# The front of a fused four-layer kernel: split first products, transposed openings of sums, a reordered style chain

## Chip, cores and metric

The kernel runs on one core of one Trainium2 chip. The metric is the device time in microseconds (us) from start to end of one execution. Before the change the median of 3 runs is 145.27 us (145.03 to 145.5).

## What is computed

The input x is 8 samples of 128 tokens of 128 features; three integers and two angles per sample steer four layers. Cut to what matters:

```python
# layer 0, per sample, c = condition (0, 1, 2)
nr  = gelu(x @ w1_nr + b1_nr) @ w2_nr + b2_nr
tsr = gelu(x @ w1_tsr + b1_tsr) @ w2_tsr + b2_tsr
h   = gelu(gelu(x @ w1_sr + b1_sr) @ w2_sr + b2_sr)       # w1_sr is 128 x 256
sr  = h @ w3_sr + b3_sr
x1  = layernorm(x + where(c == 0, nr, where(c == 1, tsr, sr))) * gamma + beta
# layer 1
h   = layernorm(x1) * ln_g + ln_b
h   = (h - mean over tokens) / sqrt(variance over tokens + 1e-8)
sty = relu((relu(emb[subject] @ hyp_w1 + .) @ hyp_w2 + .) @ sty_w1 + .) @ sty_w2 + .
h   = h * (softplus(sty[:128]) + 1e-8) + sty[128:]
g   = the two best of softmax(h @ router), over their sum  # 8 experts
x2  = x1 + sum_e g_e * (relu(h @ exp_w1[e] + .) @ exp_w2[e] + .)   # 128 -> 512 -> 128
# layer 2: down to 32, gelu, an expert chosen by an integer, up to 128, residual, layernorm
# layer 3: a rotation of pairs of features by two angles
```

## The kernel before

Each engine has its own program in a fixed order, written out by hand; semaphores tie them together. The first part, the front, treats the samples in three portions, `FRONT = ((0, 2), (2, 4), (4, 8))`: portion 0 is samples 0 and 1, portion 1 samples 2 and 3, portion 2 samples 4 to 7, "the second half" of x. After it come the expert products of layer 1, in 18 slots of an expert and two or four samples, which take most of the time, and the last two layers.

In the front TensorE (PE) makes for each portion four `first` products (line 1131: x by the two halves of w1_sr, w1_nr and w1_tsr; plain fp32) into memory banks of their own, ScalarE (ACT) puts a Gelu on each (line 531), and `second` (line 1139) is the product with w2_sr, for which the first two Gelus must be done (`l0_act`). `branch_parts` (lines 1149 to 1152) builds, for each sample, the sum x + out in a bank: it opens with a product of xb (x with the chosen bias added) by the identity, and adds the products of the Gelus with weights that are zeroed for the branches not chosen. xb comes from `biased` (line 714), the masked weights `w2m` from `masked` (line 721, 128 x 384 per sample), both on VectorE (DVE); `branch_rest` (line 1162) adds the third branch and closes the sum.

DVE makes the layernorms from bn_stats (line 771): `first_stats`, `first_rows`, `second_rows`, `second_stats`, `normed`; PE turns the rows to features (`to_features`, line 1195), `turned_stats` takes the statistics over tokens, and `style_factors` makes a factor and a term for each feature (`mulT`, `addT`), which ACT applies (`styled`, line 557). DVE then casts the result to the split kind (`hsh`, line 856) and takes the rest (`hsl`, line 858). Every inverse root is a power on GpSimd (POOL, `inverse_root`, line 472); GpSimd's queue holds them in the order of use, and they are all it has in the front but two small transfers. A chain of DVE operations that depend on one another goes through `link`, which waits for the operation before.

The expert products use the split kind `float32r`: a matrix is held as a high part (a cast) and a low part (the difference), and a product is three passes, high by high, low by high, high by low, where a plain fp32 product is one instruction pair of higher cost. For expert e `first_high(e)` on ACT (line 539) and `first_low(e)` on DVE (line 757) split the weights.

The style chain runs beside: `subjects` on DVE (lines 727 to 731) makes a one-hot matrix of the subject, PE makes five small products (`style_product(0)` to `(3)`, line 1173, and `style_last`, lines 1178 and 1179), each followed by a `style_step` on DVE. `style_rows` (lines 747 to 752) ends in `gabs`, ACT makes Exp and Ln of it (lines 618 and 620), with table loads of its own around (`bring_in`, line 523), and `style_sums` puts gamma together.

PE's order in the front is portion 0 whole, portion 1 with the style products between, `to_features(0)`, the four `first` of portion 2, `second(2)`, and then the first eight `hidden` (expert products). ACT has ten Gelus, a table load for Exp, `first_high(0)`, Exp, Ln, a table load for Gelu, then the Gelus of portion 2. SP's queue issues the transfers: the weights and x in the order of use, then the expert weights.

Of the kernel before, what the change touches and what calls it, by code (L numbers as in the profile page):

```python
# [13 lines left out]
P = 128  # L14
NB = 8
# [98 lines left out]
def build(nc, x_feat, cols, ints, angles, w_l0, w_small, rows, w1, w2, consts, out):  # L114
    ctx = ExitStack()
    with ctx:
# [47 lines left out]
        gneg = sb("gneg", [P, NB])  # L164
# [4 lines left out]
        gsum = sb("gsum", [P, NB])  # L169
        style_g = sb("style_g", [P, NB])  # L170
        style_b = sb("style_b", [P, NB])
        style_z = sb("style_z", [P, NB])
# [3 lines left out]
        xb = sb("xb", [P, NB, T])  # L176
        sid0 = sb("sid0", [S, NB])
# [56 lines left out]
        mean_h = sb("mean_h", [P, NB])  # L234
        dev_h = sb("dev_h", [P, NB])
        dev_g = sb("dev_g", [P, NB])
# [29 lines left out]

        gs = [slice(g * G, (g + 1) * G) for g in range(NG)]
# [27 lines left out]
        expo_set = sem("expo_set")  # L295
        msk_ready = sem("msk_ready")
# [163 lines left out]
        def _(pool):  # L460
# [31 lines left out]

            inverse_root(n1, 0, 2)
# [21 lines left out]
        def _(act):  # L515
# [97 lines left out]
            for f, n in L0_ORDER[0:10]:  # L613
                gelu(f, n)
            bring_in(ACT.Exp)
            first_high(0)
# [64 lines left out]
        def _(dve):  # L681
# [42 lines left out]
            def subjects():  # L724

                dve.wait_ge(ld_int, 16)
                link(V.tensor_scalar(sid0[:], intb[0:S, 1, :], 0.0, float(S), ALU.is_lt, ALU.mult))
                link(V.tensor_tensor(sid1[:], sid0[:], intb[0:S, 1, :], ALU.add))
                link(V.tensor_scalar(sid2[:], sid1[:], 0.0, float(S - 1), ALU.max, ALU.min))
                dve.wait_ge(ld_col, 16)  # L730
                V.tensor_scalar(onehot_s[:], sid2[:], col(C_IOTA, S), None, ALU.is_equal).then_inc(style_v, 1)

# [11 lines left out]
            def style_rows():  # L744
# [3 lines left out]
                link(V.tensor_scalar(gpre[:], bank[STYLE_BANK][:, 0:NB], col(C_SBG), None, ALU.add))  # L748
                V.tensor_scalar(gmax[:], gpre[:], 0.0, None, ALU.max)
                V.tensor_tensor(lng2[:], col(C_LNG), col(C_LNG), ALU.mult)  # L750
                link(V.tensor_scalar(gneg[:], gpre[:], -1.0, None, ALU.mult))
                V.tensor_tensor(gabs[:], gpre[:], gneg[:], ALU.max).then_inc(style_pre, 1)
# [65 lines left out]
            def turned_stats(f):  # L818

                dve.wait_ge(zT_mm, f + 1)  # L820
                stats(turned_part, n3, *FRONT[f])
                root = variance(n3, *FRONT[f], TOK_EPS, lng2[:])
                for i in range(2):
                    link(shift(i, f))
                return root
# [289 lines left out]
        def _(pe):  # L1115
# [26 lines left out]
            def branch_parts(f, between=lambda: None):  # L1142
# [4 lines left out]
                for b in range(lo, hi):  # L1147
# [5 lines left out]
                    if b == lo:  # L1153
                        between()
# [304 lines left out]
```

## Time and profile before

| | |
|---|---|
| median of 3 runs | 145.27 us (145.03 to 145.5) |
| the profiled execution | 145.65 us, span 143.8 us |
| PE busy | 135.7 us, 94% |
| PE weight loads | 103.2 us, 72% (beside the products) |
| ACT busy | 96.9 us, 67% |
| DVE busy | 92.8 us, 64% |
| GpSimd busy | 25.9 us, 18% |
| granted clock of PE | 0.992 of full speed over the span |

The span is the time between the first and the last recorded instruction; the execution has 1.85 us around it. PE's share says that it is the engine to look at, and that the gaps are few. In the rows below "idle before" is the time that the engine sat idle ahead of the group, and the name behind the arrow is what ended it. "PEld" is the load of PE's stationary operand, which runs beside products and waits for the same semaphores. A plain fp32 product shows as two entries, so a count of x8 is four products.

### The profile page before, as it was taken

What the parts mean: (1) busy time and instruction counts of PE and PEld (TensorE: products, weight loads), DVE (VectorE), ACT (ScalarE), POOL (GpSimd) and SP (SyncE); (2) the same over time, 40 slices, a digit from 0 to 9 for tenths busy, and PEclk for the clock granted to TensorE, in tenths of its full rate; (3) what the DMA queues carried; (4) which work ended last, traced back from release to release, by engine and by line L of the source; (5) the groups of instructions that cost most, each with busy time, mean ns of one, the idle gap of its engine ahead of it and who ended that gap; (6) DMA issues with size and microseconds to landing.
All of it is one profiled execution on the core that took longest, in us unless ns stands there. A gap on an engine that the chain in (4) does not pass through costs nothing.

```text
span 143.8 us, 2169 instructions
## 1 busy us (share of the span) xinstructions
PE 135.7 (94%) x662; PEld 103.2 (72%) x662; DVE 92.8 (64%) x313; ACT 96.9 (67%) x180; POOL 25.9 (18%) x40
## 2 busy tenths in 40 slices
PE   6969999999999999999999999999999999999950
PEld 6857845999988656465667777887888588997540
DVE  0096898965997117379877997592665624934673
ACT  4352799972829906957799999999989763555010
POOL 4001211210023205012255021120220002220110
PEclk9999999999999999999999999999999999999996
DMA  4999950000006800440865347945345103350011
GB/s 112 220 343 440 431 242 5 0 0 0 5 17 250 170 9 0 75 73 0 177 190 93 65 161 289 308 89 106 79 82 97 36 0 67 79 138 15 0 36 36
DMA packets 7195, 16.30 MB, mean 113 GB/s; under 512 B 968, under 2 KB 2176, under 8 KB 6800
## 3 DMA queue, kind: packets, MB, share of 16 engines
q1 hardware_dynamic: 4816, 12.07, 24.1%
q0 software_dynamic: 1936, 3.43, 14.8%
q10 hardware_dynamic: 432, 0.67, 1.3%
q8 instruction: 5, 0.08, 0.2%
q14 instruction: 6, 0.05, 0.1%
HBM read 12.18 MB, written 0.57 MB: 89 GB/s over the span
## 4 chain that ended last, share of the span: by engine, by line
PE 73%; issue 9%; DVE 7%; DMA 5%; POOL 3%; ACT 1%; SPq 1%; DVEq 0%; POOLq 0%; ACTq 0%
PE bank L1268 12%; PE bank L1242 9%; PE bank L1246 8%; PE bank L1243 8%; PE bank L1259 5%; DMA xf<-x_feat 5%; PE bank L1261 5%; PE bank L1260 5%; PE bank L1131 4%; POOL n_inv L472 2%; PE bank L1139 2%; PE bank L1272 2%; PE bank L1280 2%; PE bank L1287 2%; PE bank L1223 1%
## 5 line engine op out<-in xcount | busy, mean ns | idle before, releaser
L597 ACT ACTIVATE w2m<-bank,wsm 128x512 f32<-128x512 f32 (+1 forms) x60 | 35.1, 609 | 10.4 <-PE bank L1246 9.5
L1242 PE MATMUL bank<-hsh,w1h 128*128 128x512 f32 (+1 forms) x80 | 35.0, 438 | 0.3 <-DVE hsh L856 0.3
L1246 PE MATMUL bank<-hsl,w1h 128*128 128x512 f32 (+1 forms) x80 | 28.0, 350 | 0.0
L1243 PE MATMUL bank<-hsh,w1l 128*128 128x512 f32 (+1 forms) x80 | 27.9, 348 | 0.0
L1268 PE MATMUL bank<-w2m,w2raw 128*128 128x256 f32 (+1 forms) x72 | 24.3, 451 | 0.0
L949 DVE TENSOR_TENSOR hidl<-w2m,hidh 128x1024 fp32r<-128x1024 f32 x12 | 14.7, 1224 | 14.3 <-ACT hidh L601 14.3
L601 ACT ACTIVATE hidh<-bank,wsm 128x512 fp32r<-128x512 f32 x32 | 22.2, 693 | 0.0
L472 POOL TENSOR_TENSOR n_inv<-n_v,expo 128x2 f32<-128x2 f32 (+1 forms) x12 | 10.1, 841 | 58.1 <-DVE n_v L780 58.1
L1242 PEld LDWEIGHTS bank<-hsh,w1h 128*128 128x128 f32 x80 | 15.0, 188 | 6.4 <-issue 3.7
L1243 PEld LDWEIGHTS bank<-hsh,w1l 128*128 128x128 f32 x80 | 15.1, 189 | 4.2 <-issue 2.4
L1246 PEld LDWEIGHTS bank<-hsl,w1h 128*128 128x128 f32 x80 | 15.0, 188 | 2.5 <-DVE hsl L858 0.4
L597 ACT ACTIVATE hid_more<-bank,wsm 128x512 f32<-128x512 f32 (+1 forms) x20 | 11.5, 601 | 6.2 <-PE bank L1246 5.5
L1268 PEld LDWEIGHTS bank<-w2m,w2raw 128*128 128x128 f32 x72 | 12.7, 189 | 3.0 <-issue 1.4
L1259 PE MATMUL bank<-hidh,w2h 128*128 128x512 f32 x32 | 12.9, 403 | 0.0
L531 ACT ACTIVATE branch<-bank,colt 128x256 f32<-128x256 f32 (+1 forms) x15 | 7.7, 541 | 7.5 <-PE bank L1131 6.4
L771 DVE BATCH_NORM_STATS2 n_st<-bank 128x6 f32<-128x128 f32 x24 | 5.6, 287 | 11.0 <-PE bank L1195 7.1
L1261 PE MATMUL bank<-hidl,w2h 128*128 128x512 f32 x32 | 12.6, 395 | 0.0
L1260 PE MATMUL bank<-hidh,w2l 128*128 128x512 f32 x32 | 12.5, 391 | 0.0
L483 POOL DMA_DIRECT2D branch<-z x7 | 6.0, 861 | 32.7 <-DVE z L966 28.9
L1131 PE MATMUL bank<-xf,wl 128*128 128x256 f32 (+1 forms) x24 | 8.0, 462 | 1.2 <-DMA xf<-x_feat 1.1
L483 POOL DMA_DIRECT2D branch<-x x6 | 5.2, 859 | 17.9 <-DVE x L966 15.8
L1268 PE MATMUL bank<-hid_more,w2raw 128*128 128x256 f32 (+1 forms) x24 | 8.3, 449 | 0.0
(162 smaller groups left out, 208.6 us busy)
## 6 DMA issues: line engine op xcount, KB each, us to landing
xb<-gates_all SPq DMA_DIRECT2D x7, 256.0 KB, 3.8
cg<-gates_all SPq DMA_DIRECT2D x7, 256.0 KB, 4.1
branch<-z POOLq DMA_DIRECT2D x7, 256.0 KB, 4.5
w1raw<-w SPq DMA_DIRECT2D x1, 1536.0 KB, 11.0
w2raw<-w SPq DMA_DIRECT2D x1, 1536.0 KB, 14.1
branch<-x POOLq DMA_DIRECT2D x6, 256.0 KB, 4.0
rot<-rot_all SPq DMA_DIRECT2D x1, 1536.0 KB, 7.7
w1raw<-w SPq DMA_DIRECT2D x1, 512.0 KB, 8.5
```

The lines of the kernel that those rows point to most:

```text
L472: V.tensor_tensor(n.inv[:, lo:hi], n.v[:, lo:hi], expo[:, 0:hi - lo], ALU.pow).then_inc(inv_ready, 1)
L597: ins = A_(chunk(hid, n), src, ACT.Relu, bias=b)
L601: ins = A_(chunk(hidh, n), src, ACT.Relu, bias=b)
L949: V.tensor_tensor(hidl[u % NBUF][:], hid[u % NHID], hidh[u % NBUF][:].bitcast(F32), ALU.subtract).then_inc(hid_lo, 1)
L1131: M(o, wl0[:, n, :], xf[:, cols_of_tokens(*FRONT[f])], start=True, stop=True).then_inc(l0_mm, 1)
L1242: M(o, w1h[w][:, cs], high, start=True, stop=False)
L1243: M(o, w1l[w][:, cs], high, start=False, stop=False)
L1246: M(o, w1h[w][:, cs], low, start=False, stop=True).then_inc(hid_mm, 1)
L1259: M(o, w2h[e % NW][:, cs], chunk(hidh, n), start=first, stop=False)
L1260: M(o, w2l[e % NW][:, cs], chunk(hidh, n), start=False, stop=False)
L1261: M(o, w2h[e % NW][:, cs], chunk(hidl, n), start=False, stop=last).then_inc(hid_used, 1)
L1268: M(o, w2raw[:, e, cs], chunk(hid, n), start=first, stop=last).then_inc(hid_used, 1)
```

## The change

On GpSimd, ahead of the first inverse root, stand now `subjects` (moved from DVE, with a cast of the integers ahead, each step waiting for the one before) and `front_parts` twice: the high and low parts of the first four weight matrices and of the second half of x, each an operation over 128 x 512 (a copy to `float32r` and a subtraction). They are held in the buffers `hidh[0]` and `hidl[0]`, used by the experts only later. The `first` products of portion 2 are made of three passes from these parts, behind a wait for `front_lo`. `branch_parts` opens each sum with `is_transpose=True` in place of a plain product by the identity. PE's order changes: each style product comes one place earlier (`style_product(3)` now ahead of `second(1)`, `style_last` ahead of `branch_parts(1)`), `to_features(0)` goes behind two `first` of portion 2, and five spare products of the identity by itself stand ahead of `second(2)`. DVE's order follows, `first_low(0)` goes behind `style_sums`. On ACT `first_high(0)` goes from behind the table load for Exp to ahead of the last two Gelus of portion 1. `gabs` takes one operation where it took two, the factors three after the root, with no shifts before.

```diff
...
 hidh = [sb(f"hidh{i}", [P, 2 * GT], F32R) for i in range(NBUF)]
 hidl = [sb(f"hidl{i}", [P, 2 * GT], F32R) for i in range(NBUF)]
 gates01 = xb[:].rearrange("p b t -> p (b t)")
+
+front_high, front_low = hidh[0], hidl[0]
+wl0h, wl0l = (t[:, 0:4 * P] for t in (front_high, front_low))
+xfh, xfl = (t[:, 4 * P:] for t in (front_high, front_low))
 gs = [slice(g * G, (g + 1) * G) for g in range(NG)]
 half = [slice(h * GT, (h + 1) * GT) for h in range(NG)]
...
             entry = pool.value_load(domain[0:1, b:b + 1], min_val=0, max_val=ND + 1)
             V.tensor_copy(adapt_one[:, b, :], expert_of(adapt_w, entry)).then_inc(adapt_picked, 1)
+    def subjects():
+
+        pool.wait_ge(ld_int, 16)
+        V.tensor_copy(sidf[:], intb[0:S, 1, :]).then_inc(sid_ready, 1)
+        pool.wait_ge(sid_ready, 1)
+        V.tensor_scalar(sid0[:], sidf[:], 0.0, float(S), ALU.is_lt, ALU.mult).then_inc(sid_ready, 1)
+        pool.wait_ge(sid_ready, 2)
+        V.tensor_tensor(sid1[:], sid0[:], sidf[:], ALU.add).then_inc(sid_ready, 1)
+        pool.wait_ge(sid_ready, 3)
+        V.tensor_scalar(sid2[:], sid1[:], 0.0, float(S - 1), ALU.max, ALU.min).then_inc(sid_ready, 1)
+        pool.wait_ge(sid_ready, 4)
+        pool.wait_ge(ld_col, 16)
+        V.tensor_scalar(onehot_s[:], sid2[:], col(C_IOTA, S), None, ALU.is_equal).then_inc(style_v, 1)
+
+    def front_parts(h, low, raw, count):
+
+        V.tensor_copy(h, raw).then_inc(front_hi, 1)
+        pool.wait_ge(front_hi, count)
+        V.tensor_tensor(low, raw, h.bitcast(F32), ALU.subtract).then_inc(front_lo, 1)
+
+    subjects()
+    pool.wait_ge(ld_wl0a, 16)
+    front_parts(wl0h, wl0l, wl0[:, 0:4, :].rearrange("p n d -> p (n d)"), 1)
+    pool.wait_ge(ld_xf[2], 16)
+    front_parts(xfh, xfl, xf[:, half[1]], 2)
     inverse_root(n1, 0, 2)
     inverse_root(n2, 0, 2)
     inverse_root(n3, 0, 2)
...
     act.wait_ge(warm_set, 1)
     bring_in(ACT.Gelu)
     act.wait_ge(ld_col, 16)
-    for f, n in L0_ORDER[0:10]:
+    for f, n in L0_ORDER[0:8]:
         gelu(f, n)
+    first_high(0)
+    gelu(1, 3)
+    gelu(1, 4)
     bring_in(ACT.Exp)
-    first_high(0)
     act.wait_ge(style_pre, 1)
     A_(gexp[:], gabs[:], ACT.Exp, scale=-1.0).then_inc(style_exp, 1)
     act.wait_ge(style_exp, 1)
...
             V.tensor_tensor(w2m[:, b, :, :], wl0[:, 6:9, :], over_last(msk[:, b, :], D),
                             ALU.mult).then_inc(w2m_ready, 1)
-    def subjects():
-
-        dve.wait_ge(ld_int, 16)
-        link(V.tensor_scalar(sid0[:], intb[0:S, 1, :], 0.0, float(S), ALU.is_lt, ALU.mult))
-        link(V.tensor_tensor(sid1[:], sid0[:], intb[0:S, 1, :], ALU.add))
-        link(V.tensor_scalar(sid2[:], sid1[:], 0.0, float(S - 1), ALU.max, ALU.min))
-        dve.wait_ge(ld_col, 16)
-        V.tensor_scalar(onehot_s[:], sid2[:], col(C_IOTA, S), None, ALU.is_equal).then_inc(style_v, 1)
-
     def style_step(n, out_ap, parts, bias, relu):
         in_ap = bank[STYLE_BANK][0:parts, 0:NB]
...
         dve.wait_ge(style_mm, 5)
         V.tensor_scalar(style_b[:], bank[STYLE_BANK][:, NB:2 * NB], col(C_SBB), None, ALU.add)
         link(V.tensor_scalar(gpre[:], bank[STYLE_BANK][:, 0:NB], col(C_SBG), None, ALU.add))
+        V.scalar_tensor_tensor(gabs[:], gpre[:], -1.0, gpre[:], ALU.mult, ALU.max).then_inc(style_pre, 1)
         V.tensor_scalar(gmax[:], gpre[:], 0.0, None, ALU.max)
         V.tensor_tensor(lng2[:], col(C_LNG), col(C_LNG), ALU.mult)
-        link(V.tensor_scalar(gneg[:], gpre[:], -1.0, None, ALU.mult))
-        V.tensor_tensor(gabs[:], gpre[:], gneg[:], ALU.max).then_inc(style_pre, 1)
     def first_low(e):
...
         dve.wait_ge(zT_mm, f + 1)
         stats(turned_part, n3, *FRONT[f])
-        root = variance(n3, *FRONT[f], TOK_EPS, lng2[:])
-        for i in range(2):
-            link(shift(i, f))
-        return root
+        return variance(n3, *FRONT[f], TOK_EPS, lng2[:])
     def style_sums():
         dve.wait_ge(style_ln, 1)
-        link(V.tensor_tensor(gsum[:], gmax[:], gln[:], ALU.add))
-        link(V.tensor_scalar(style_g[:], gsum[:], TOK_EPS, None, ALU.add))
-        link(V.tensor_scalar(style_z[:], style_g[:], col(C_LNG), None, ALU.mult))
-
-    def shift(i, f):
+        link(V.scalar_tensor_tensor(style_g[:], gmax[:], TOK_EPS, gln[:], ALU.add, ALU.add))
+
+    def style_factors(f, root):
         m = slice(*FRONT[f])
-        if i == 0:
-            return V.tensor_scalar(mean_h[:, m], n3.mv[:, m, 0], col(C_LNG), col(C_LNB), ALU.mult, ALU.add)
-        if i == 1:
-            return V.tensor_scalar(dev_h[:, m], mean_h[:, m], -1.0, col(C_LNB), ALU.mult, ALU.add)
-        return V.tensor_tensor(dev_g[:, m], dev_h[:, m], style_g[:, m], ALU.mult)
-
-    def style_factors(f, root):
-
-        m = slice(*FRONT[f])
-        link(shift(2, f))
         dve.wait_ge(inv_ready, root)
-        V.tensor_tensor(mulT[:, m], n3.inv[:, m], style_z[:, m], ALU.mult)
-        link(V.tensor_tensor(tmpT[:, m], n3.inv[:, m], dev_g[:, m], ALU.mult))
-        V.tensor_tensor(addT[:, m], style_b[:, m], tmpT[:, m], ALU.add).then_inc(style_mul, 1)
+        link(V.scalar_tensor_tensor(mulT[:, m], style_g[:, m], col(C_LNG), n3.inv[:, m], ALU.mult, ALU.mult))
+        link(V.tensor_tensor(tmpT[:, m], n3.mv[:, m, 0], mulT[:, m], ALU.mult))
+        V.tensor_tensor(addT[:, m], style_b[:, m], tmpT[:, m], ALU.subtract).then_inc(style_mul, 1)
     def split_styled(f):
...
     branch_biases()
     biased(0, 2)
     masked(0, 2)
-    subjects()
+    style_step(1, seT[:], SE, None, False)
     biased(2, 4)
     masked(2, 4)
-    style_step(1, seT[:], SE, None, False)
+    style_step(2, hyp1[:], SH, col(C_HB1), True)
     q0 = first_stats(0)
-    style_step(2, hyp1[:], SH, col(C_HB1), True)
+    style_step(3, hyp2[:], SH, col(C_HB2), False)
     dve.wait_ge(ld_rows, 16)
     first_rows(0)
-    style_step(3, hyp2[:], SH, col(C_HB2), False)
+    style_step(4, sty1[:], SH // 2, col(C_SB1, SH // 2), True)
     second_rows(0, q0)
-    style_step(4, sty1[:], SH // 2, col(C_SB1, SH // 2), True)
     q0 = second_stats(0)
     style_rows()
     normed(0, q0)
-    first_low(0)
     q0 = turned_stats(0)
     style_sums()
+    first_low(0)
     style_factors(0, q0)
     q1 = first_stats(1)
     split_styled(0)
...
     def first(f, n):
         o = l0_bank(f, n)
-        M(o, wl0[:, n, :], xf[:, cols_of_tokens(*FRONT[f])], start=True, stop=True).then_inc(l0_mm, 1)
+        if f == 2:
+            w = slice(n * P, (n + 1) * P)
+            pe.wait_ge(front_lo, 2)
+            M(o, wl0h[:, w], xfh, start=True, stop=False)
+            M(o, wl0l[:, w], xfh, start=False, stop=False)
+            M(o, wl0h[:, w], xfl, start=False, stop=True).then_inc(l0_mm, 1)
+        else:
+            M(o, wl0[:, n, :], xf[:, cols_of_tokens(*FRONT[f])], start=True, stop=True).then_inc(l0_mm, 1)
     def second(f):
...
             ins = M(o, wl0[:, 4 + c, :], (h1a, h1b)[c][:, g, cols], start=(c == 0), stop=(c == 1))
         ins.then_inc(l0_mm, 1)
-    def branch_parts(f, between=lambda: None):
+    def branch_parts(f):
         lo, hi = FRONT[f]
         pe.wait_ge(xb_ready, f + 1)
         pe.wait_ge(l0_act, L0_ORDER.index((f, 3 if f < 2 else 4)) + 1)
         for b in range(lo, hi):
             g, t = within_half(b, b + 1)
-            M(y_part(b), xb[:, b, :], ident, start=(b == lo), stop=False)
+            M(y_part(b), xb[:, b, :], ident, start=(b == lo), stop=False, is_transpose=True)
             pe.wait_ge(w2m_ready, b + 1)
             M(y_part(b), hn[:, g, t], w2m[:, b, 0, :], start=False, stop=False)
             M(y_part(b), ht[:, g, t], w2m[:, b, 1, :], start=False, stop=False)
-            if b == lo:
-                between()
     def branch_rest(f):
...
     pe.wait_ge(ld_xf[1], 16)
     first(1, 0)
     first(1, 1)
+    pe.wait_ge(ld_style, 16)
+    style_product(0)
     pe.wait_ge(ld_cst, 16)
     branch_parts(0)
-    pe.wait_ge(ld_style, 16)
-    style_product(0)
+    style_product(1)
     branch_rest(0)
     first(1, 2)
-    style_product(1)
+    style_product(2)
     first(1, 3)
-    style_product(2)
+    style_product(3)
     second(1)
-    style_product(3)
-    branch_parts(1, style_last)
+    style_last()
+    branch_parts(1)
     branch_rest(1)
-    pe.wait_ge(ld_xf[2], 16)
-    to_features(0)
     first(2, 0)
     first(2, 1)
+    to_features(0)
     first(2, 2)
     first(2, 3)
+    pe.wait_ge(style_pre, 1)
+    spare_products(SPARE_BANK, 5, ident)
     second(2)
     for n in range(8):
         hidden(n)
```

## Rows read from the trace of the kernel before

**Rows 1.** Page, part 1: engine, busy us, share of the span, instructions.

```profile
PE 135.7 (94%) x662; PEld 103.2 (72%) x662; DVE 92.8 (64%) x313; ACT 96.9 (67%) x180; POOL 25.9 (18%) x40
```

**Rows 2.** Timeline, PE: start us, us, engine, line, op, names, count [idle before <-releaser].

```profile
9.25 1.13 PE L1131 MATMUL bank<-xf,wl 128*128 128x256 f32 x4 [1.10 <-DMA xf<-x_feat]
...
14.01 1.11 PE L1139 MATMUL bank<-branch,wl 128*128 128x256 f32 x4
...
18.59 3.60 PE L1131 MATMUL bank<-xf,wl 128*128 128x512 f32 x8
...
22.24 1.96 PE L1139 MATMUL bank<-branch,wl 128*128 128x512 f32 x4
```

**Rows 3.** Timeline, PE's weight loads, at the second product of the second half.

```profile
22.21 0.30 PEld L1139 LDWEIGHTS bank<-branch,wl 128*128 128x128 f32 x2 [0.85 <-ACT branch L531]
```

**Rows 4.** Timeline, ACT, front.

```profile
15.16 0.47 ACT L531 ACTIVATE branch<-bank,colt 128x256 f32<-128x256 f32 x1 [0.71 <-PE bank L1139]
...
17.06 0.61 ACT L539 ACTIVATE w1h<-w1raw 128x512 fp32r<-128x512 f32 x1
...
17.72 0.21 ACT L618 ACTIVATE gexp<-gabs 128x8 f32<-128x8 f32 x1
...
20.87 1.23 ACT L531 ACTIVATE branch<-bank,colt 128x512 f32<-128x512 f32 x2
```

**Rows 5.** Timeline, DVE, front.

```profile
6.81 0.32 DVE L699 TENSOR_SCALAR msk<-intb 128x8 f32<-128x8 int32 x3 [5.77 <-DMA intb<-ints]
...
9.29 0.15 DVE L727 TENSOR_SCALAR sid<-intb 32x8 f32<-32x8 int32 x1
...
10.00 0.46 DVE L714 TENSOR_SCALAR xb<-xf,l_b 128x128 f32<-128x128 f32 x2
...
11.96 0.16 DVE L740 COPY seT<-bank 64x8 f32<-64x8 f32 x1 [0.56 <-PE bank L1173]
...
12.60 0.50 DVE L771 BATCH_NORM_STATS2 n_st<-bank 128x6 f32<-128x128 f32 x2 [0.48 <-PE bank L1162]
...
17.52 0.17 DVE L752 TENSOR_TENSOR gabs<-gpre,gneg 128x8 f32<-128x8 f32 x1
```

**Rows 6.** Chain of waits: start us, us to the next step, what, count.

```profile
18.75 3.44 PE bank L1131 x8
...
27.02 0.44 PE bank L1201 x4
...
33.81 0.89 PE bank L1162 x8
...
59.40 0.23 PE bank L1243
```

**Rows 7.** Timeline, GpSimd (POOL), all of the span.

```profile
2.57 0.13 POOL L464 MEMSET expo<- 128x4 f32 x1
...
13.74 0.71 POOL L472 TENSOR_TENSOR n_inv<-n_v,expo 128x2 f32<-128x2 f32 x1 [11.05 <-DVE n_v L780]
...
69.14 0.20 POOL L491 COPY adapt_one<-wsm 33x33 f32 x1 [0.94 <-issue]
...
74.78 1.25 POOL L491 COPY adapt_one<-wsm 33x33 f32 x1 [0.83 <-issue]
```

**Rows 8.** Timeline, DVE, beside the last copy of GpSimd.

```profile
74.74 1.23 DVE L949 TENSOR_TENSOR hidl<-w2m,hidh 128x1024 fp32r<-128x1024 f32 x1 [1.06 <-ACT hidh L601]
```

**Rows 9.** Timeline, SP's queue, front.

```profile
2.59 0.44 SPq L407 DMA_DIRECT2D xf<-x_feat  x1
```

**Rows 10.** DMA view: transfer, queue, count, KB each, us to landing.

```profile
xf<-x_feat SPq DMA_DIRECT2D x1, 256.0 KB, 7.5
```

**Rows 11.** Timeline, DVE, factors of samples 2 and 3.

```profile
31.37 0.16 DVE L848 TENSOR_TENSOR mulT<-n_inv,style_z 128x2 f32<-128x2 f32 x1 [0.23 <-POOL n_inv L472]
...
31.71 1.02 DVE L721 TENSOR_TENSOR w2m<-wl,msk 128x384 f32<-128x384 f32 x2
```

**Rows 12.** Timeline, PE, first product with the second half's styled rows.

```profile
58.93 0.47 PE L1242 MATMUL bank<-hsh,w1h 128*128 128x512 f32 x1 [0.32 <-DVE hsh L856]
```

More of the change, by code:

```diff
@@ L163, in build @@
         gpre = sb("gpre", [P, NB])
-        gneg = sb("gneg", [P, NB])
         gmax = sb("gmax", [P, NB])
@@ L168, in build @@
         gln = sb("gln", [P, NB])
-        gsum = sb("gsum", [P, NB])
         style_g = sb("style_g", [P, NB])
         style_b = sb("style_b", [P, NB])
-        style_z = sb("style_z", [P, NB])
         lng2 = sb("lng2", [P, 1])
@@ L176, in build @@
         xb = sb("xb", [P, NB, T])
+        sidf = sb("sidf", [S, NB])
         sid0 = sb("sid0", [S, NB])
@@ L233, in build @@
         mulT = sb("mulT", [P, NB])
-        mean_h = sb("mean_h", [P, NB])
-        dev_h = sb("dev_h", [P, NB])
-        dev_g = sb("dev_g", [P, NB])
         tmpT = sb("tmpT", [P, NB])
@@ L295, in build @@
         expo_set = sem("expo_set")
+        sid_ready = sem("sid_ready")
+        front_hi = sem("front_hi")
+        front_lo = sem("front_lo")
         msk_ready = sem("msk_ready")
```

## The prediction

> **What bounds the kernel now.** I read the page's busy times first, then the front (0 to 24 us) engine by engine in the timeline, then the chain of waits, then the two later places that the change touches. TensorE (PE) is busy 94% of the span, ScalarE (ACT) and VectorE (DVE) two thirds, GpSimd (POOL) 18% [rows 1]. So a microsecond counts only if PE starts its later work earlier or has less of it.
>
> In the front PE is tied at both ends. It can't start the products of samples 2 and 3 before 9.25, when their transfer lands [rows 2]. The `second` product of samples 4 to 7 (line 1139) starts at 22.24, and its weight load at 22.21 was released by ACT's Gelu, not by PE's own work [rows 3]. ACT starts the two Gelus that it needs at 20.87; back from there lie a table load, the Ln, another table load and the Exp, which started at 17.72. Ahead of the Exp ACT made `first_high(0)`, from 17.06 on [rows 4]. The input of the Exp, gabs, was ready at 17.52 + 0.17 = 17.69 [rows 5]: the two ended together. That chain, and not PE's speed, sets 22.24.
>
> **The change part by part.**
>
> *`first_high(0)` goes ahead of the last Gelus.* ACT idles 0.71 before its Gelu at 15.16 [rows 4], so the moved copy (0.61) lies in idle time. The Exp can start at 17.06 instead of 17.72: 0.66 us, if gabs keeps up.
>
> *Products and style steps before `second(1)`.* A 128-column fp32 product costs PE 0.89 / 4 = 0.22, a transpose of that size 0.44 / 4 = 0.11 [rows 6]. `branch_parts(0)` opens two sums by transposes: 0.22 less. Ahead of `second(1)` PE now has one more style product, some 0.2. It also waits there for the third style step, which DVE makes after the sums' statistics. I work forward: 9.25, two products to 10.15, style 0 to 10.4, branch parts 1.1, style 1 0.3, rest 0.44, so the sums stand at 12.4 against 12.60 [rows 5]; statistics 0.9 and the step 0.2 give 13.5, style 3 0.25, and `second(1)` starts at 13.8 to 13.9 against 14.01 [rows 2]. I take 0.15 us. gabs: `style_last` ends at about 15.3, DVE has first rows, second rows and second statistics before it and comes to it at 15.95; two additions and the one operation that replaces gneg and the maximum (0.55) give 16.5, before ACT's 16.9. The term of the ACT chain is 0.66 + 0.15 = 0.8 us; its bounds are 0.66 and 0.95.
>
> *First products of samples 4 to 7 in three parts.* Now 3.44 / 4 = 0.86 each; a 512-column pass of the split kind takes 0.23 [rows 6], three 0.69, so 0.17 x 4 = 0.69 us less. It buys nothing: PE would be done at about 19.8, the spare products (5 x 0.22 = 1.1) take it to 20.9, and the Gelu that `second(2)` waits for ends at 21.3. What hides the gain also hides the spare products. If that wait were gone, the 0.69 and not the spare 1.1 would count, so at most nothing is to be had.
>
> *GpSimd's new work.* It starts with the integers at 6.81 [rows 5]. No row shows a 512-column elementwise operation of GpSimd. From the memset of 4 columns (0.13) and the copy of 33 (0.20) [rows 7] a column costs at most 2.4 ns, 1.3 us for 512; from below stands DVE's 1.23 / 1024 = 1.2 ns a column [rows 8], 0.6 us. I take the middle, 0.95: 3.8 us for the four, between 2.4 and 5.2. Five small operations of 0.2 with their waits give 8.1 for the subjects, well ahead of the 10.15 at which PE asks; the weights' two end at 10.1, when the second half of x lands (2.59 + 7.5 = 10.1, [rows 9, 10]), and the last at 12.2. Behind them in the queue is the first inverse root, which ran at 13.74 [rows 7] and will be asked for at about 13.3. PE asks for the parts at about 16.8. With the middle value this is hidden; with 5.2 the root is 0.3 late, still covered by DVE's first rows.
> The Trainium skill's GPSIMD Engine Reference, Performance versus the Vector engine, gives 4497 ns for a two-input addition of 2048 fp32 columns; by it a subtraction would be about 1.1 us, an estimate that no row here shows, and the term would stay nothing.
>
> *DVE loses the subjects*, 10.00 - 9.29 = 0.71 us [rows 5], and the shifts, and idles 0.56 and 0.48 before its steps at 11.96 and 12.60 [rows 5]. That is 1.75 us of slack before the first statistics; taken alone it moves nothing, as they wait for PE.
>
> *Transposes in `branch_parts(2)`.* Four save 4 x 0.11 = 0.45 on PE, in a stretch where PE is the bound. But the weights of samples 6 and 7 are masked by DVE only from 31.71 on, behind the factors [rows 11]. The new factors are three operations in a row after the root instead of two in step and one: 0.2 later, so 31.9. The masked pair takes 1.02, and sample 7 is ready at 32.95, where PE, without a wait, would ask at 32.75 and for sample 6 at 32.2 against 32.45. A stall of 0.25 remains: 0.2 us net, between 0 and 0.45.
>
> *Factors of samples 4 to 7.* The removed shifts lay beside GpSimd's root. The longer tail behind the root stands in the chain root, factors, styled rows, cast, PE, and PE waits there already (58.93, released by the cast) [rows 12]. This costs 0.2 us, between 0 and 0.25.
>
> **Sum.** 0.8 + 0.2 - 0.2 = 0.8 us. The profiled execution took 145.65 us (span 143.8), so 144.85; it stands 0.38 above the median of the runs, 145.27, and the change is carried over: 144.5 us. By the bounds of the terms the likeliest case reaches from 144.1 to 144.9. Both kernels are PE-bound after the front, and nothing anchored in absolute time lies behind it, so I let the gain run to the end.
>
> **Rivals.**
>
> *A, slower: the two engines block each other in both directions.* A GpSimd copy that takes 0.20 alone took 1.25 when it started at 74.78, within the 1.23 of a DVE subtraction with two SBUF inputs from 74.74 on [rows 7, 8]. So GpSimd waits for such an operation. If DVE likewise waits while GpSimd streams, its `biased` and `masked` between 8 and 12 us pay for the whole of GpSimd's 3.8 us. Less the slack of 1.75, the first statistics are 2.05 late; steps, `second(1)` and the Exp follow them, and 2.05 less the 0.66 makes 1.4 us slower, 146.7. It decides from 2.4 us of blocking on. As product 1 of the style chain and the casts from PSUM leave some of GpSimd's time harmless, I price it at half the way, 146.0. Against it: the small copies at 69 to 74 us cost DVE next to nothing, but they are short.
> The Trainium skill's SBUF — State Buffer, Who interferes with whom, calls the shared port pair an exclusive lock: a DVE operation with two SBUF inputs and a GpSimd operation that reads SBUF block whichever comes second. On GpSimd's side the trace agrees (1.25 against 0.20); DVE's side no row here shows, and by the rule this rival would be the forecast.
>
> *B, a smaller gain: only GpSimd waits.* Its four operations then wait for four `masked` (4 x 0.5 = 2.0) and end at 14.3; the root comes at 15.1 instead of 14.1, second rows 0.7 later, gabs at 17.25. The Exp is 0.4 later than in my case: 0.4 us of gain, 144.9.
>
> *C, a larger gain.* DVE masks samples 6 and 7 in time and the stall at 58.93 absorbs the longer factors: 0.8 + 0.45 = 1.25 us, 144.0.
>
> *D, nothing.* Another ACT or PE wait takes the place of the Exp, 145.3: PE waiting for style step 3 is the likeliest place.
>
> **Chances.** My case 0.40, A 0.27, B 0.20, C 0.08, D 0.05. The forecast is the likeliest case's, 144.5. The range is 143.9 to 146.1, which takes in C and the middle of A and leaves out A's far end. 0.3% (0.44 us) is about what can be told from no change here. Faster by more: 0.35 of my case, 0.08 of B, all of C: 0.51. Slower: 0.24 of A and a little of D, 0.26. Same: 0.23.
>
> **What would show it.** ACT's Exp at about 16.9 and the `second` product of samples 4 to 7 at about 21.4. GpSimd's four large operations near 0.95 us each and over by 12.5; DVE's `masked` at 0.55 each as before. If these stretch to 1 us and more, A is at work; if only GpSimd's do, B. A wait of PE before sample 6 in `branch_parts(2)` shows the 0.25. The forecast is wrong if the Exp doesn't move, whatever its cause.

## The result, and the profile after

The changed kernel takes 146.55 us (median of 12 runs, 146.03 to 147.37), the kernel before 145.23 (12 runs, 144.35 to 146.1). The ratio is 1.0083 with a 95% interval of 1.0063 to 1.0103: slower, by 0.9 to 1.5 us. The forecast was 144.5 with a range of 143.9 to 146.1, so it missed the sign and the range.

The profiled execution took 146.97 us with a span of 145.1, against 145.65 and 143.8. From its page, the busy times (engine, busy us, share, instructions) and the shares of the chain that ended last:

```profile
PE 135.6 (93%) x668; PEld 103.9 (72%) x668; DVE 93.1 (64%) x297; ACT 96.9 (67%) x180; POOL 31.8 (22%) x49
...
PE 67%; DVE 13%; issue 10%; DMA 4%; POOL 4%; ACT 1%; DVEq 0%; POOLq 0%; ACTq 0%
```

PE does as much as before [rows 1], on a span that is 1.3 us longer. What is new is DVE with 13% of the chain, where it had 7%. The loss is made in the front. GpSimd's timeline there (start us, us, engine, line, op, names, count, idle time before):

```profile
9.33 0.60 POOL L511 CAST hidh<-wl 128x512 fp32r<-128x512 f32 x1
10.01 1.46 POOL L513 TENSOR_TENSOR hidl<-wl,hidh 128x512 fp32r<-128x512 f32 x1
11.42 0.94 POOL L511 CAST hidh<-xf 128x512 fp32r<-128x512 f32 x1
12.44 1.32 POOL L513 TENSOR_TENSOR hidl<-xf,hidh 128x512 fp32r<-128x512 f32 x1
15.74 0.72 POOL L474 TENSOR_TENSOR n_inv<-n_v,expo 128x2 f32<-128x2 f32 x1 [1.99 <-DVE n_v L799]
```

and DVE's at the same time:

```profile
7.63 0.33 DVE L728 TENSOR_SCALAR msk<-intb 128x8 f32<-128x8 int32 x3 [6.60 <-DMA intb<-ints]
...
9.19 2.70 DVE L750 TENSOR_TENSOR w2m<-wl,msk 128x384 f32<-128x384 f32 x2
...
11.88 0.75 DVE L743 TENSOR_SCALAR xb<-xf,l_b 128x128 f32<-128x128 f32 x2
12.55 2.09 DVE L750 TENSOR_TENSOR w2m<-wl,msk 128x384 f32<-128x384 f32 x2
...
14.70 0.48 DVE L790 BATCH_NORM_STATS2 n_st<-bank 128x6 f32<-128x128 f32 x2
```

The rows of line 750 are the masked weights, two samples each. A pair took 1.02 and 1.01 us in the kernel before (line 721, at 8.35 and 10.39); here it took 2.70 beside the weights' cast and subtraction on GpSimd, and 2.09 beside the second subtraction. The xb pair at 11.88 took 0.75 in place of 0.46 [rows 5], beside the cast of x. These are 1.68 + 0.29 + 1.08 = 3.05 us by which DVE's own instructions were longer. The integers, with which DVE starts, also landed later in this execution, 7.63 against 6.81. Less the slack of 1.75 us that DVE had, this makes 3.05 + 0.82 - 1.75 = 2.12, and the first statistics start at 14.70 against 12.60 [rows 5], 2.10 later. So 0.82 of the sum is not the change's doing: in the traces of this case the integers land anywhere from 6.75 to 8.18, in old and new kernels alike. From there the delay goes on through ACT:

```profile
17.23 0.47 ACT L558 ACTIVATE branch<-bank,colt 128x256 f32<-128x256 f32 x1 [0.96 <-PE bank L1149]
...
19.12 0.19 ACT L647 ACTIVATE gexp<-gabs 128x8 f32<-128x8 f32 x1
...
22.25 1.23 ACT L558 ACTIVATE branch<-bank,colt 128x512 f32<-128x512 f32 x2
```

The last Gelu of samples 2 and 3 starts at 17.23 against 15.16. The moved `first_high` gives 0.66 back, so the Exp is 1.40 late and the Gelus of samples 4 to 7 (22.25 against 20.87) 1.38 [rows 4]. PE:

```profile
9.55 1.13 PE L1141 MATMUL bank<-xf,wl 128*128 128x256 f32 x4 [1.29 <-DMA xf<-x_feat]
...
14.83 0.39 PE L1181 MATMUL bank<-hyp,wsm 128*128 128x8 f32 x2 [0.79 <-DVE hyp L758]
...
16.06 1.13 PE L1149 MATMUL bank<-branch,wl 128*128 128x256 f32 x4
...
23.63 1.96 PE L1149 MATMUL bank<-branch,wl 128*128 128x512 f32 x4
```

PE waits 0.79 for style step 2 (line 758), `second(1)` starts 2.05 late and `second(2)` 1.39 late [rows 2]. Two rows from further on:

```profile
33.84 0.49 PE L1161 MATMUL bank<-w2m,branch 128*128 128x128 f32 x2
...
60.48 0.47 PE L1250 MATMUL bank<-hsh,w1h 128*128 128x512 f32 x1 [0.42 <-DVE hsh L860]
```

The first is the product behind the opening of sample 6. The opening starts at 33.50 and takes 0.11, so PE waits 0.23 for the masks of sample 6. The second shows the wait for the cast of the second half's styled rows, 0.42 against 0.32 [rows 12]. The chain of waits (start us, us to the next step, what, count) of the kernel before enters the front with the transfer of x:

```profile
1.65 7.55 DMA xf<-x_feat
```

In the changed kernel it reads:

```profile
1.29 6.32 DMA intb<-ints
8.79 0.48 DVE xb L743 x2
9.27 2.61 DVE w2m L750 x2
11.96 0.67 DVE xb L743 x2
12.63 2.01 DVE w2m L750 x2
16.13 1.06 PE bank L1149 x4
```

It now enters with the integers' transfer and runs through DVE's xb and masked weights, and then by way of PE and DVE to `second(1)` (16.13). DVE, which had 1.75 us of slack, has become what bounds the front.

### The profile page after: what moved, and what is told of

Same layout as the page of the kernel before. It is cut to its first block, busy times and chain, and to the rows that moved or that the text cites. A ratio compares the mean times of both kernels' runs of the same rounds, so it can differ in the third digit from the quotient of the medians.

```text
span 145.1 us, 2174 instructions
## 1 busy us (share of the span) xinstructions
PE 135.6 (93%) x668; PEld 103.9 (72%) x668; DVE 93.1 (64%) x297; ACT 96.9 (67%) x180; POOL 31.8 (22%) x49
## 4 chain that ended last, share of the span: by engine, by line
PE 67%; DVE 13%; issue 10%; DMA 4%; POOL 4%; ACT 1%; DVEq 0%; POOLq 0%; ACTq 0%
PE bank L1276 11%; PE bank L1250 9%; PE bank L1254 8%; PE bank L1251 8%; PE bank L1267 5%; PE bank L1268 5%; PE bank L1269 5%; DMA intb<-ints 4%; DVE w2m L750 4%; POOL n_inv L474 3%; PE bank L1149 2%; PE bank L1280 2%; PE bank L1288 2%; PE bank L1295 2%; DVE n_st L790 2%
## 5 line engine op out<-in xcount | busy, mean ns | idle before, releaser
L970 DVE SCALAR_TENSOR_TENSOR z<-bank,wsm,xb 128x512 f32<-128x512 f32 (+1 forms) x9 | 6.2, 686 | 3.0 <-PE bank L1276 3.0
## 6 DMA issues: line engine op xcount, KB each, us to landing
w2raw<-w SPq DMA_DIRECT2D x1, 1536.0 KB, 13.9
```

## The experiments

The experiments ran in three groups (e1 to e4, e5 to e8, e9 to e12), each group on one chip together with the kernel before, and all ratios are to it. Medians of different groups are compared by their ratios. PE starts its products of samples 2 and 3 at 8.2 to 9.6 us in most traces, with the landing of x's second part, and at 10.5 and 10.7 in e10 and e12 (below). So where I compare traces I count from that start.

**e1: the parts and spare products out** (of the changed kernel).

```diff
-pool.wait_ge(ld_wl0a, 16)
-front_parts(wl0h, wl0l, ...)
-pool.wait_ge(ld_xf[2], 16)
-front_parts(xfh, xfl, ...)
 ...
-pe.wait_ge(style_pre, 1)
-spare_products(SPARE_BANK, 5, ident)        # and first(2, n) plain fp32 again
```

> The changed kernel without its parts: GpSimd keeps only the subjects, the first products of samples 4 to 7 are plain fp32 again, the five spare products are gone; all else is the changed kernel. Theory P (VectorE waits for the shared port while GpSimd streams its four 128x512 operations, and that alone makes the change slower): the masked weights take 1.02 us a pair again instead of 2.70 and 2.09, the first statistics start by 12.6 us, the Exp at 16.9 to 17.2 instead of 19.12, and the time is 0.4 to 0.9 us below the kernel before (144.3 to 144.8). Theory Q (the order is at fault: TensorE waits for style step 3 ahead of the second product of samples 2 and 3, and the integers' landing now sets VectorE's start): the pairs take 1.02 but the Exp stays at 18.5 or later and the time is 0.5 us or more above the kernel before.

Measured: 144.92 us, ratio 0.9965 (0.9939 to 0.9991). Without the parts the kernel is 1.6 us faster than the changed one (146.55), more than the whole loss, and the rest of the change is a small gain, though 0.1 us above the range that I gave for it. DVE:

```profile
8.37 1.02 DVE L746 TENSOR_TENSOR w2m<-wl,msk 128x384 f32<-128x384 f32 x2
...
11.10 1.01 DVE L746 TENSOR_TENSOR w2m<-wl,msk 128x384 f32<-128x384 f32 x2
...
12.85 0.50 DVE L786 BATCH_NORM_STATS2 n_st<-bank 128x6 f32<-128x128 f32 x2 [0.41 <-PE bank L1161]
```

But theory Q was not empty. PE's weight loads, just ahead of `second(1)`, ACT's Exp, and `second(2)`:

```profile
14.01 0.19 PEld L1172 LDWEIGHTS bank<-hyp,wsm 128*64 128x64 f32 x2 [0.51 <-DVE hyp L758]
```

```profile
17.29 0.19 ACT L643 ACTIVATE gexp<-gabs 128x8 f32<-128x8 f32 x1
```

```profile
21.80 1.96 PE L1140 MATMUL bank<-branch,wl 128*128 128x512 f32 x4 [0.54 <-ACT branch L554]
```

PE waits 0.51 for style step 3, `second(1)` starts at 14.22, later than the 14.01 of before (PE starts the products of samples 2 and 3 at 9.25 in both), and the Exp at 17.29, where I had 16.9.

**e2: GpSimd's program of the change in the kernel before, the parts unread.**

```diff
+subjects(); front_parts(wl0h, wl0l, ..., 1); front_parts(xfh, xfl, ..., 2)   # on GpSimd, ahead of the first root
-subjects()                                                                   # on DVE
```

> The kernel before with GpSimd's program of the changed one: subjects and the four 128x512 operations run on GpSimd, but nobody reads the parts; TensorE, ScalarE and VectorE keep the old order, and the products stay plain fp32. Theory P: VectorE's masked weights stretch as in the changed kernel (a pair well over 1.5 us), the first statistics start at 14 us or later, and with no gain from the moved first_high the loss is the whole delay: 1.5 to 2.0 us above the kernel before (146.7 to 147.3). Theory Q: VectorE has 0.7 us less work and the old order, so the time is that of the kernel before within 0.3 us.

Measured: 147.72 us, ratio 1.0152 (1.0109 to 1.0194). DVE's masked pairs:

```profile
9.33 2.70 DVE L754 TENSOR_TENSOR w2m<-wl,msk 128x384 f32<-128x384 f32 x2
...
12.70 2.08 DVE L754 TENSOR_TENSOR w2m<-wl,msk 128x384 f32<-128x384 f32 x2
```

PE, ACT and DVE have the old order and the old products here, so order and split products are no cause of the stretch. DVE even has less work than in the kernel before. `second(2)` starts at 24.41 against 22.24, 2.17 late, which is the loss of 2.2 us (0.0152 of 145.3): nothing gives 0.66 back. The time is above the 147.3 at which my range ended; the integers landed at 7.77 here, 0.96 later than in the trace before.

**e3: GpSimd busy at the same place, but only writing** (on e2, the code simplified).

```diff
-V.tensor_copy(h, raw)
+V.memset(hidl[count][:, 0:512], 0.0)
-V.tensor_tensor(low, raw, h, ALU.subtract)
+V.memset(hidh[count][:], 0.0)
```

> As the kernel with unused parts, but GpSimd's four large operations only write: memsets of 512 and 1024 columns in place of the copy and the subtraction, twice. GpSimd is busy at the same place and reads nothing. If what blocks VectorE is GpSimd's reading beside VectorE's second SBUF input (theory P in its narrow form): the masked pairs take 1.02 us and the time is the kernel before's, 145.2, within 0.3 us. If any GpSimd operation blocks VectorE, or GpSimd's queue delays the first inverse root: pairs over 1.5 us, or a root later than 14.5 us, and 0.5 us or more above the kernel before. The xb operations (one SBUF input) may stretch in either case.

Measured: 145.44 us, ratio 1.0009 (0.9982 to 1.0036). GpSimd's first two memsets, then DVE:

```profile
9.17 0.52 POOL L517 MEMSET hidl<- 128x512 f32 x1
9.74 0.96 POOL L519 MEMSET hidh<- 128x1024 f32 x1
```

```profile
8.64 1.13 DVE L747 TENSOR_SCALAR xb<-xf,l_b 128x128 f32<-128x128 f32 x2
9.04 1.02 DVE L754 TENSOR_TENSOR w2m<-wl,msk 128x384 f32<-128x384 f32 x2
9.98 1.33 DVE L747 TENSOR_SCALAR xb<-xf,l_b 128x128 f32<-128x128 f32 x2
11.23 1.01 DVE L754 TENSOR_TENSOR w2m<-wl,msk 128x384 f32<-128x384 f32 x2
```

The four memsets are 3.0 us of work, where the four operations of the change are 3.7 undisturbed (2 x 0.60 + 1.26 + 1.27). The masked pairs (two SBUF inputs) take 1.02 and 1.01 right beside them. The xb pairs (one SBUF input) have longer records, 1.13 and 1.33 in place of 0.48 and 0.46. Only the second costs DVE time: behind the first the masked pair starts 0.40 later, as in the kernel before, behind the second 1.25 later in place of 0.39 [rows 5]. So GpSimd's being busy is not the cause, nor is its queue: a GpSimd operation that reads SBUF holds up DVE's operation with two SBUF inputs, and one that only writes held up this fp32 tensor_scalar alone. Most of that 0.86 us fell into DVE's slack: counted from PE's start of the products of samples 2 and 3, the first statistics come 3.65 us later in e3 and 3.36 in the kernel before. The trace agrees here with the Trainium skill's SBUF — State Buffer, Who interferes with whom: a two-input operation contends only with GpSimd operations that read SBUF, and the 2-port modes, which a tensor_scalar can take, contend with any.

**e4: the weights' parts ahead of the subjects** (on the changed kernel).

```diff
+pool.wait_ge(ld_wl0a, 16)
+front_parts(wl0h, wl0l, ..., 1)
 subjects()
-pool.wait_ge(ld_wl0a, 16)
-front_parts(wl0h, wl0l, ..., 1)
```

> The changed kernel with one move on GpSimd: the parts of the weights, whose transfer lands at 5.2 us, go ahead of the subjects, which wait for the integers at 6.8 to 7.7. Theory P: the first two large operations run before VectorE has work (5.3 to 7.3), the masked pair of samples 0 and 1 takes 1.02 instead of 2.70, only the pair of samples 2 and 3 is stretched; the first statistics start 0.8 to 1.5 us earlier than in the changed kernel and the time falls by as much, to 145.2 to 145.8. Theory Q: the time stays within 0.3 us of the changed kernel's 146.55, as the order of the other engines is unchanged.

Measured: 145.25 us, ratio 0.9996 (0.9964 to 1.0027), 1.3 us below the changed kernel. GpSimd and DVE:

```profile
4.65 1.26 POOL L513 TENSOR_TENSOR hidl<-wl,hidh 128x512 fp32r<-128x512 f32 x1
...
9.84 1.66 POOL L511 CAST hidh<-xf 128x512 fp32r<-128x512 f32 x1 [1.04 <-DMA xf<-x_feat]
```

```profile
8.61 1.02 DVE L750 TENSOR_TENSOR w2m<-wl,msk 128x384 f32<-128x384 f32 x2
...
9.62 0.47 DVE L743 TENSOR_SCALAR xb<-xf,l_b 128x128 f32<-128x128 f32 x2
10.01 1.01 DVE L750 TENSOR_TENSOR w2m<-wl,msk 128x384 f32<-128x384 f32 x2
```

The weights' subtraction runs before DVE has any work. For samples 2 and 3 I expected a stretched pair, but DVE's operations kept their times, and it was GpSimd's cast, begun at 9.84 in the middle of the xb pair, that took 1.66 in place of 0.60: it ended at 11.50, 0.48 behind the masked pair. So either engine can be the one that waits. Which one it is can't be read from the recorded starts: in the changed kernel the masked weights of 9.19 started 0.14 ahead of GpSimd's cast of 9.33, and there the cast kept its 0.60 while the masked pair was stretched. The same work at another place in one queue removes the loss. It still shows no gain over e1 (144.92): PE is done with the split products at 19.49, fills with spare products, and `second(2)` starts at 20.84, when the Gelu is ready. That is 12.63 after PE's start of the products of samples 2 and 3 (8.21), against 12.55 in e1.

**e5: two style products back at their old places** (on e1).

```diff
-style_product(3); second(1); style_last(); branch_parts(1)
+second(1); style_product(3); branch_parts(1, style_last)
```

> The kernel without parts (e1), with two of TensorE's style products back at their old places: the third behind the second product of samples 2 and 3, the last one inside branch_parts(1). In e1 TensorE waited 0.51 us for style step 3 ahead of that second product, which started at 14.22 against 14.01 before. Theory Q in part (the order costs): it starts by 13.9, the Exp moves from 17.29 to 16.9, and the time is 0.2 to 0.4 us below e1 (144.5 to 144.7). Rival: gabs, which e1 had ready at 16.75, now comes later than ScalarE is free and takes the gain: Exp at 17.2 or later, time that of e1 (144.9) within 0.15.

Measured: 145.0 us, ratio 0.9964 (0.9946 to 0.9983), that of e1. ACT's Exp:

```profile
17.22 0.21 ACT L643 ACTIVATE gexp<-gabs 128x8 f32<-128x8 f32 x1 [0.54 <-DVE gabs L765]
```

`second(1)` starts at 13.63, or 4.48 after the start of the products of samples 2 and 3 in place of 4.97 in e1, but now ACT waits 0.54 for gabs. The rival held: the one order is late at `second(1)`, the other at gabs, and the Exp is where it was.

**e6: the old factors** (on e1).

```diff
-return variance(...)
+root = variance(...); link(shift(0, f)); link(shift(1, f)); return root   # and shift 2, mulT and tmpT in step, addT
```

> The kernel without parts (e1), with the factors and style sums of the kernel before (shifts beside the root, two operations in step and one behind the root). My price of the new factors was 0.2 us at the masks of sample 6 and 0.2 at the first product with the second half's styled rows. If that holds: TensorE's wait for the masks of sample 6 shrinks or goes, its wait near 58.7 goes from 0.42 to 0.32, and the time is 0.2 to 0.4 us below e1 (144.5 to 144.7). Rival: VectorE's longer work ahead of the first factors (three shifts, two more sums) delays the styled rows of samples 0 and 1, for which ScalarE already waited 0.42 us in e1: hidden products start later, and the time is 0.1 to 0.5 us above e1.

Measured: 145.36 us, ratio 1.0 (0.998 to 1.0021), above e1 by 0.5 us, at the edge of what the intervals can tell. PE, first product with the styled rows of samples 0 and 1:

```profile
24.18 0.36 PE L1261 MATMUL bank<-hsh,w1h 128*128 128x256 f32 x1 [0.56 <-DVE hsh L876]
```

In the order of the change the factors of samples 0 and 1 come behind `first_low(0)`, and with the shifts in front they are late: ACT waits 1.39 for them and PE 0.56. The rival held, and the price is larger than it looks: from `second(2)` to the first pass of 512 columns it is 20.85 us in e6 and 19.99 in e1, 0.86 more, part of which a faster layout gives back later (below).

**e7: the transposes alone** (on the kernel before).

```diff
-M(y_part(b), xb[:, b, :], ident, start=(b == lo), stop=False)
+M(y_part(b), xb[:, b, :], ident, start=(b == lo), stop=False, is_transpose=True)
```

> The kernel before with one edit: the eight sums of branch_parts open with a transpose. 0.11 us less on TensorE for each of the four of samples 4 to 7 (0.45), less a wait for the masks of sample 6 of about 0.1, and nothing or 0.2 in the front, where ScalarE's table loads set the time: 0.3 to 0.5 us below the kernel before (144.8 to 145.0). Rival: the masks eat it all, and the time is that of the kernel before within 0.15.

Measured: 144.6 us, ratio 0.9954 (0.9933 to 0.9976): 0.7 us (0.35 to 0.97), no less than e1 with all the rest, though the intervals of the two overlap. PE:

```profile
8.85 1.13 PE L1131 MATMUL bank<-xf,wl 128*128 128x256 f32 x4 [0.60 <-DMA xf<-x_feat]
...
21.46 1.95 PE L1139 MATMUL bank<-branch,wl 128*128 128x512 f32 x4
```

From the start of the products of samples 2 and 3 to `second(2)` it is 12.61 us against 22.24 - 9.25 = 12.99 [rows 2]. e1 needs 21.80 - 9.25 = 12.55. So of the 0.44 that the front gains without the parts, the transposes alone bring 0.38, and `first_high`, the new order and the rest 0.06 on top. Behind the front, from `second(2)` to the end of the span, e7 needs 121.35 us against 121.60: another 0.25 for the four openings of samples 4 to 7, less the wait for the masks. Together 0.63, which is what the times show.

**e8: e5 and e6 together.**

```diff
 # the diffs of e5 and e6
```

> The two edits of e5 and e6 together, on the kernel without parts: first_high early, transposes, subjects on GpSimd, the early style products 0 to 2, and otherwise the old order and the old factors. If both priced costs are real and add: 0.4 to 0.8 us below e1, 144.1 to 144.5, the fastest of all. If either of their rivals holds: 144.6 to 144.9.

Measured: 145.27 us, ratio 0.9982 (0.9953 to 1.001). Both rivals hold, PE waits 0.28 for the styled rows and ACT 0.54 for gabs. The time is worse than the 144.6 to 144.9 that I gave for them, too.

**e12, e10: where the tiles lie.** The same passes ran faster in e6 and e8 than in e1 and before, although nothing in that stretch differed. What differed was the address of the tiles: small tensors taken out or put in move all behind them. Each tensor takes its size per partition, counted up from the first one (this assumes that sizes are rounded up to 32 bytes). So counted, hsh and the split weights lie the following bytes beyond a multiple of 128: 64 and 0 in the kernel before and e7, 0 and 96 in the changed kernel, e1, e4 and e5, 0 and 0 in e6 and e8.

```diff
+gap_a = sb("gap_a", [P, 16])        # e12: ahead of hs
 hs = sb("hs", [P, NB, T])
 ...
+gap_b = sb("gap_b", [P, 16])        # e12: behind hsl; e10: [P, 40] here and no gap_a
```

> The kernel before with two unused gaps of 64 bytes per partition in SBUF, one ahead of hs and one behind hsl, and nothing else: hsh and hsl then begin at multiples of 128 bytes (64 beyond one before), the split weights and hidden buffers stay at multiples of 128. The removal of small tensors by the change moved these addresses too, and in the runs so far a period of six 512-column passes took 1.397 us with the layout of before, 1.386 with that of the changed kernel and 1.360 in e6 and e8, where both stand at multiples of 128. Theory L (the place of the tiles sets the pace): 1.360 a period from the start of the split outputs on and 0.5 to 0.7 us below the kernel before (144.6 to 144.9). Rival: the pace in e6 and e8 comes from something else in them; then the time is that of the kernel before within 0.2.

> The kernel without parts (e1) with one unused gap of 160 bytes per partition behind hsl, which gives it the layout of e6 (weights and hidden buffers at multiples of 128 bytes instead of 96 beyond). Theory L: the eight hidden products from 40 us on lose 0.13 us and the later periods go from 1.386 to 1.360: 0.5 to 0.7 us below e1 (144.2 to 144.5), and by comparison with e6 (145.36 in the same layout) the new factors are worth 0.9 us, which e1 against e6 hid. Rival: no difference from e1 (144.9) within 0.2.

Measured: e12 145.05 us, ratio 0.9988 (0.9965 to 1.001); e10 144.57, ratio 0.9954 (0.9926 to 0.9983). The traces are clear where the times are not. PE's first pass of the first and the last of 14 periods (six passes of 512 columns each), in the kernel before:

```profile
92.52 0.40 PE L1242 MATMUL bank<-hsh,w1h 128*128 128x512 f32 x1
...
112.07 0.40 PE L1242 MATMUL bank<-hsh,w1h 128*128 128x512 f32 x1
```

and in e12:

```profile
93.88 0.39 PE L1244 MATMUL bank<-hsh,w1h 128*128 128x512 f32 x1
...
112.92 0.39 PE L1244 MATMUL bank<-hsh,w1h 128*128 128x512 f32 x1
```

19.55 us against 19.04, that is 1.396 and 1.360 a period; over the whole stretch from 66.7 to 115.5 us of the kernel before it is 0.55 us, and e10 gains 0.54 on e1 behind `second(2)`. In the medians only about 0.15 of this shows, in both pairs; e12's interval reaches to 0.5. The profiled executions were themselves slow ones (146.44 and 145.84). In e12 the first four products took 3.75 us in place of 1.96, though the granted clock shows 1.00 there, and those of samples 2 and 3 started late:

```profile
5.83 3.75 PE L1133 MATMUL bank<-xf,wl 128*128 128x256 f32 x8 [0.53 <-DMA xf<-x_feat]
...
10.69 1.03 PE L1133 MATMUL bank<-xf,wl 128*128 128x256 f32 x4
```

What makes some executions begin so stays open. By the times alone the layout's effect isn't settled; the traces show it in every kernel with this layout. e10 settles one thing more: it has the layout of e6, and its ratio is 0.9954 against 1.0, so in the order of the change the new factors are worth about 0.7 us (0.84 in the traces, from `second(2)` to the first pass of 512 columns), which e1 against e6 partly hid.

**e9: transposes and gaps; e11: the new factors and gabs on top.**

```diff
 # e9: the diffs of e7 and e12; e11: and style_rows, turned_stats, style_sums, style_factors of the change, old order
```

> The kernel before with the transposes (e7) and the two gaps of e12. If the two are independent they add: 0.9 from e7, 0.6 from the layout: 143.8 to 144.3. If theory L is wrong: that of e7, 144.6 to 144.8.

> As e9, and besides the new gabs and the new factors of the change, in the order of the kernel before on all engines; subjects on VectorE, no parts. The front's styled rows of samples 0 and 1 are ready sooner but TensorE waits there for ScalarE's Gelus, so nothing in the front; later the longer tail behind the root costs 0.1 to 0.2 at the masks of sample 6 and 0.1 at the first product with the second half's styled rows: 0 to 0.3 us above e9. Rival, if the new factors are a gain wherever they stand: 0.2 to 0.5 us below e9.

Measured: e9 143.67 us (7 runs), ratio 0.9912 (0.9881 to 0.9944), the fastest; e11 144.56, ratio 0.9959 (0.9936 to 0.9981). e9's interval ends at 144.4 us, below the 144.6 to 144.8 of no layout effect. e11, in the same layout, comes out no faster than e7, so the size in the times stays uncertain. Counted from the products of samples 2 and 3, e11 loses 0.12 us to e9 up to the transposed gates and another 0.13 up to the first product with the second half's styled rows, where PE waits 0.41 in place of 0.29. That is the cost of the longer tail behind the root, 0.25 of the 0.9 between the medians. The rest isn't explained by these traces; the profiled executions stand the other way round (144.34 and 144.10), because PE's products of samples 2 and 3 start 0.46 later in e9's (9.10 against 8.64).

## Why the prediction was wrong

*The step that failed is GpSimd's new work, priced at nothing.* I costed it by its own queue alone (parts done by 12.2, the root in time, PE served). As far as the queue goes this was about right: the casts and subtractions take 0.60 and 1.27 where undisturbed, on average my 0.95, the last part was done at 13.76, and PE never waited for the parts. What it did to DVE I had put into rival A with a chance of 0.27. e1, e2 and e3 show that rival's mechanism as the cause: GpSimd's reads put 3.05 us into DVE's operations, and the first statistics came 2.1 us late.

The working of A had 2.05 us and 146.7 for it. I then halved it to 146.0, for reasons that no row priced, and cut the range at 146.1. Had its worked-out price stood, the range would have held the time. But that its 2.05 meets the measured 2.10 is partly luck. It took all of GpSimd's 3.8 us as DVE's loss, where the trace has 3.05, and the integers' late landing (0.82) fills the gap. With 3.05 alone the sum is 3.05 - 1.75 - 0.66 = 0.64 us, or 145.9, inside my range. The slack of 1.75 had held only for integers that land at 6.81. In e6 they landed at 7.92 and the first statistics still came 3.59 us after PE's start, as in e1 with 6.81: without the parts this late landing cost nothing, while with them no slack was left for it. How much of the loss in the median is this, no run separates.

*The reading of the rows.* [rows 7, 8] showed one direction of the wait. I took the other direction as unlikely because small copies cost DVE next to nothing; but a copy of 33 columns (0.20 us) is too short to tell. With one direction in the rows, and two-input operations of DVE right beside GpSimd's subtractions in the plan, A should have had more than 0.27.

*ACT's chain, 0.8 us: not met even without the parts.* e1 got 0.43 at the Exp (17.29 for 17.72), and e7, with the transposes alone, 0.37. The 0.66 of `first_high` was there, but PE's wait for style step 3 (0.51) and, in e5, gabs (0.54) took it back. I had `second(1)` at 13.8 to 13.9 and it came at 14.22. The steps that I listed up to the sums add to 12.24, not to the 12.4 that I wrote, and the sums' end came at 12.81: the working left out the time between engines, such as the last products of the sums, which take 0.71 from start to end where I counted 0.44, and the gaps around the style products.

*Transposes, 0.2 net behind the front: about right* (0.25 in e7's trace, the wait for the masks of sample 6 0.23 in the trace after and 0.12 in e6 with the old factors). What I had too small is their part in the front: 0.38 in e7, where I had counted two openings, 0.22, within the 0.15 for `second(1)`.

*Factors, 0.2 for the worse: about right in the trace* (0.1 in the changed kernel, 0.25 in e11 against e9), with the reservation that in the order of the change they are a gain (e6 and e10).

*Split first products, nothing: right.* e4 has them without the stretched masked weights and isn't faster than e1. *The gain runs to the end: right in kind*, only that it is a loss. The 1.39 at `second(2)` are 1.30 at the first pass of 512 columns (43.55 for 42.25), 1.55 at the second half's styled rows (60.48 for 58.93) and 1.30 at the end of the span; the parts of this are too small to see in the times.

## What to carry to other kernels

Before work is put on GpSimd, list DVE's operations in the same stretch. Where DVE's read two SBUF inputs and GpSimd's read SBUF, count their times one after the other and not side by side (here 3.05 us of 3.7 were added to DVE's). Use the time before DVE's first work, or beside operations that read PSUM: in e4 the second subtraction (1.27) and the first statistics (0.49) ran side by side and neither was stretched. In a change of many parts, run each part alone: here one line (the transposes) did as well as the whole change without its parts. Count a slack only for the landing times that you have seen, and look at more than one execution for them. And don't shave a rival's worked-out price without a row.

## What the runs showed of the hardware

GpSimd and DVE hold each other up in both directions: a GpSimd cast took 1.66 us in place of 0.60 beside DVE's xb and masked weights (e4), DVE's masked pair 2.70 in place of 1.02 beside GpSimd's reads (the changed kernel). GpSimd's memsets left the two-input pairs at 1.02 and 1.01 and stretched a tensor_scalar pair from 0.46 to 1.33 (e3). An fp32 opening by transpose takes 0.11 us on PE where the product by the identity takes 0.22. By the traces, the pace of 512-column split passes hangs on where the tiles lie: six of them took 1.396, 1.386 and 1.360 us in three layouts that differ by 64 to 160 bytes per partition, and eight hidden products at 40 us 0.13 us more with the weights at 96 beyond a multiple of 128. e12 differs from the kernel before in nothing but two unused gaps. Which of the tiles matters was not separated, and the times show only part of the effect.
